# A re-ordered prologue, and folds, scans and maxima put elsewhere in the steps of a four-layer residual kernel

### What does this kernel compute?

```python
# x: [8, 512, 256]
def L0(x, W1, b1, v, type):            # masked pooling
    scores = tanh(x @ W1 + b1) @ v     # [8, 512]
    mask = prefix (l <= j) | postfix (l >= j) | cloze (l != j), by type of the sequence
    p = softmax(where(mask, scores[:, None, :], -1e30), axis=-1)
    return einsum('bjl,bld->bjd', p, x) / mask.sum(-1)
def L1(x, cat, W, b):                  # one 256x256 matrix per category
    return einsum('bti,bio->bto', x, W[cat]) + b[cat][:, None, :]
def L2(x, e, wi, wo, ...):             # 256 -> 1024 -> 256, common and expert LoRA (rank 16, factor 2)
    h = relu(x @ wi.T + 2*lora(x, common_wi) + 2*lora(x, expert_wi[e]))
    return h @ wo.T + 2*lora(h, common_wo) + 2*lora(h, expert_wo[e])
def L3(y, zX, zY, zR):                 # Laplacian with reflected edges, and a reaction term
    return zX * lap_x(y) + zY * lap_y(y) + zR * y * (1 - y)
x = x + L0(x); x = x + L1(x); x = x + L2(x); x = x + L3(x)
```

### What was edited?

In the prologue the loads of the third and fourth x go ahead of those of the LoRA factors, and the loads of the fifth to eighth x ahead of wo. The second projection stands beside the first scans in place of filler matmuls (keep_warm), its tanh ahead of the first exponentials; the pooling of sequence 0 is split in its own part and the carried part; the first rounding of p goes from ScalarE to VectorE; counts, folds, LoRA splits, x1 splits, the third score and the fourth projection change places. In the steps, folds 0 and 1 of the next sequence go ahead of the fourth hidden block, and weight sums on VectorE ahead of the carry and p splits. In step 0 the scans, the join and the block maxima are spread over VectorE's list; the spread of the maxima goes from the end of step 0 into step 1, with the carry sums and logits of sequence 2 behind it.

```diff
--- before.py
+++ after.py
@@ -265,19 +265,17 @@
             load_xn(0, 0)
             sp.wait_ge(s["ld_ids"], 16)
             load_mask(0)
+            load_xT(2)
+            load_xT(3)
             for raw, common_d in ((la_raw, la_common_d), (lb_raw, lb_common_d)):
                 sp.dma_start(raw[0:4 * RC, :], common_d).then_inc(s["ld_common"], 16)
             load_lora(0)
-            load_xT(2)
-            load_xT(3)
             load_wc(0, 0)
             sp.dma_start(wi[:, :, :], wi_d).then_inc(s["ld_wi"], 16)
+            for b in range(XR, B):
+                load_xT(b)
             sp.dma_start(wo[:, :, :], wo_d).then_inc(s["ld_wo"], 16)
-            load_xT(4)
-            load_xT(5)
-            load_xT(6)
             load_xn(1, 1)
-            load_xT(7)
             for b in range(1, B):
                 load_mask(b)
 
@@ -427,7 +425,7 @@
                 pe.matmul(xb[1][:, :], cb[:, CB_ID:CB_ID + P], diagmask[:, ds(n, 1), :].broadcast_to([P, J, P]),
                           start=False, stop=True).then_inc(s["logit_mm"], 1)
 
-            def pool_block(n, j):
+            def pool_own(n, j):
 
                 if j == 0:
                     pe.wait_ge(s["c_done"], n + 1)
@@ -436,14 +434,23 @@
                     pe.wait_ge(s["h_lo_done"], n + 1)
                     if isinstance(n, int) and n == 0:
                         pe.wait_ge(s["ones_done"], 2)
-                    if isinstance(n, int) and n in (0, 2):
-                        pe.wait_ge(s["coef_done"], group(n) + 1)
                 elif j > 1:
                     pe.wait_ge(s["x1_done"], J * n + j - 1)
                 cols = slice(j * P, (j + 1) * P)
                 split_matmul(xb[j % 2][:, 0:ND], p_hi[:, cols], p_lo[:, cols], h_hi[:, j, :], h_lo[:, j, :], True, False)
+
+            def pool_carried(n, j):
+
+                if j == 0 and isinstance(n, int) and n in (0, 2):
+                    pe.wait_ge(s["coef_done"], group(n) + 1)
+                cols = slice(j * P, (j + 1) * P)
                 pe.matmul(xb[j % 2][:, 0:ND], coef[group(n)][:, cols], cs[:, :], start=False, stop=True)\
                     .then_inc(s["num_mm"], 1)
+
+            def pool_block(n, j):
+
+                pool_own(n, j)
+                pool_carried(n, j)
 
             def turn(n, j):
 
@@ -546,38 +553,41 @@
                     pe.matmul(ob[:, 0, :], zeros[:, 0:P], zeros[:, :], start=True, stop=True)
 
             pe.wait_ge(s["warm_zero"], 1)
-            keep_warm(18)
+            keep_warm(15)
             pe.wait_ge(s["ld_w1"], 16)
             project(0)
             keep_warm(3)
             score_rows(0)
             score(0)
-            keep_warm(12)
+            keep_warm(3)
+            project(1)
             logits(0)
             spread_blocks()
             spread_rows()
+            score(1)
             carry_sums(0, 0)
-            project(1)
-            pool_block(0, 0)
-            pool_block(0, 1)
-            score(1)
-            fold(0, FOLDS[0])
+            for j in range(2):
+                pool_own(0, j)
+            for j in range(2):
+                pool_carried(0, j)
             pool_block(0, 2)
             pool_block(0, 3)
-            fold(0, FOLDS[1])
             for j in range(J):
                 turn(0, j)
+            fold(0, FOLDS[0])
+            fold(0, FOLDS[1])
             project(2)
             layer1(0)
+            project(3)
             fold(0, FOLDS[2])
             fold(0, FOLDS[3])
-            score(2)
-            project(3)
 
             def step(b, slot):
                 n = b + 1
                 hidden(b, 0)
                 first = isinstance(b, int) and b == 0
+                if first:
+                    score(2)
                 hidden(b, 1)
                 if first:
                     score(3)
@@ -586,8 +596,10 @@
                 else:
                     fold(b, FOLDS[6])
                     fold(b, FOLDS[7])
-                carry_sums(n, slot)
-                logits(n)
+                second = isinstance(b, int) and b == 1
+                if not second:
+                    carry_sums(n, slot)
+                    logits(n)
                 if first:
                     hidden(b, 2)
                     fold(b, FOLDS[6])
@@ -595,15 +607,20 @@
                     score_rows(1)
                     hidden(b, 3)
                     output(b, 0)
-                    output(b, 1)
                 else:
                     output(b, 0)
+                    if second:
+                        spread_maxima()
                     hidden(b, 2)
-                    output(b, 1)
+                output(b, 1)
+                fold(n, FOLDS[0])
+                fold(n, FOLDS[1])
+                if second:
+                    carry_sums(n, slot)
+                    logits(n)
+                if not first:
                     hidden(b, 3)
                 output(b, 2)
-                fold(n, FOLDS[0])
-                fold(n, FOLDS[1])
                 hidden(b, 4)
                 pool_block(n, 0)
                 pool_block(n, 1)
@@ -624,8 +641,6 @@
                 fold(n, FOLDS[5])
                 output(b, 6)
                 output(b, 7)
-                if first:
-                    spread_maxima()
 
             step(0, 1)
             step(1, 0)
@@ -661,8 +676,9 @@
                     cols = slice(l * P, (l + 1) * P)
                     act.activation(xb[1][:, cols], xb[1][:, cols], ACT.Exp,
                                    bias=scol[group(n)][:, l, ds(n, 1)]).then_inc(s["exp_done"], 1)
-                act.wait_ge(s["exp_done"], J * (n + 1))
-                act.activation(p_hi[:, :], xb[1][:, :], ACT.Copy).then_inc(s["p_hi_done"], 1)
+                if not (isinstance(n, int) and n == 0):
+                    act.wait_ge(s["exp_done"], J * (n + 1))
+                    act.activation(p_hi[:, :], xb[1][:, :], ACT.Copy).then_inc(s["p_hi_done"], 1)
 
             def round_carry(n):
 
@@ -767,6 +783,7 @@
             tanh(0)
             split_h(0)
             act.wait_ge(s["ld_cf"], 16)
+            tanh(1)
             exps(0)
             spread_e(0)
             spread_coef(0)
@@ -774,17 +791,16 @@
             round_coef(0)
             act.wait_ge(s["ld_common"], 2 * 16)
             round_lora(0, 0)
-            tanh(1)
             split_wc(0)
             round_lora(0, 1)
+            split_x1(0)
+            tanh(2)
             split_w(0, 0)
-            split_x1(0)
             split_w(0, 1)
-            tanh(2)
             bias_x2(0)
+            tanh(3)
             split_w(0, 2)
             split_w(0, 3)
-            tanh(3)
             split_h(1)
             spread_e(1)
 
@@ -800,8 +816,9 @@
                     split_w(b, 5)
                     round_lora(n, 0)
                     copy_rows()
-                if isinstance(b, int) and b == 1:
-                    round_coef(1)
+                    round_carry(n)
+                    exps(n)
+                    relu_hidden(b, 2)
                 split_w(b, 6)
                 split_w(b, 7)
                 if last:
@@ -809,11 +826,16 @@
                     for k in range(2, KF):
                         relu_hidden(b, k)
                     return
-                relu_hidden(b, 2)
+                if isinstance(b, int) and b == 1:
+                    spread_coef(1)
+                    spread_e(n)
                 if not first:
+                    relu_hidden(b, 2)
+                    if isinstance(b, int) and b == 1:
+                        round_coef(1)
                     linear(b - 1)
-                round_carry(n)
-                exps(n)
+                    round_carry(n)
+                    exps(n)
                 relu_hidden(b, 3)
                 round_lora(n, 1)
                 relu_hidden(b, 4)
@@ -833,9 +855,6 @@
                 bias_x2(n)
                 split_w(n, 4)
                 split_w(n, 5)
-                if first:
-                    spread_coef(1)
-                    spread_e(n + 1)
 
             step(0)
             step(1)
@@ -980,6 +999,11 @@
                 v.wait_ge(s["c_hi_done"], n + 1)
                 v.scalar_tensor_tensor(out=cs[:, :], in0=xb[0][:, 0:ND], scalar=cf[:, ds(n + CF_CLO, 1)],
                                        in1=cs[:, :].bitcast(F32), op0=ALU.mult, op1=ALU.add).then_inc(s["c_done"], 1)
+
+            def round_p_first():
+
+                v.wait_ge(s["exp_done"], J)
+                v.tensor_copy(p_hi[:, :], xb[1][:, :]).then_inc(s["p_hi_done"], 1)
 
             def split_p(n):
                 v.wait_ge(s["p_hi_done"], n + 1)
@@ -1001,9 +1025,10 @@
                                            in1=xn[:, ds(n & 1, 1), j, 0:D].rearrange("p o d -> p (o d)"), op0=ALU.mult,
                                            op1=ALU.add).then_inc(s["x1_done"], 1)
 
-            def split_lora(n, g):
-
-                for i, cols in enumerate(LORA[g]):
+            def split_lora(n, g, parts=range(2)):
+
```

(61 more changed lines are left out.)

### What did one profiled run look like?

How to read it: one execution, slowest core, us unless ns; L and a number is a source line. 1 busy time by engine, 2 the same in 40 slices (tenths; PEclk the granted TensorE clock), 3 DMA queues, 4 the chain that set the end, 5 groups by cost and what they waited for, 6 DMA issues and landing times.

```text
span 294.2 us, 4999 instructions
## 1 busy us (share of the span) xinstructions
PE 279.8 (95%) x1365; PEld 214.9 (73%) x1365; DVE 219.7 (75%) x357; ACT 170.9 (58%) x300; POOL 190.3 (65%) x159
## 2 busy tenths in 40 slices
PE   8988998997998999999999999999999999999995
PEld 3436576775786887788788878787878877888772
DVE  1759846994669796888778795979597968874565
ACT  2266676552775657755693569457765676455212
POOL 1414295558369945995499738993699459935802
PEclk9999999997999999999999999999999999999999
DMA  7999420150121413061216031412223130012012
GB/s 251 239 414 375 118 46 3 24 136 0 45 64 48 115 74 96 12 163 68 75 38 160 0 137 41 108 52 107 72 70 91 74 107 0 0 75 71 0 71 74
DMA packets 15687, 27.32 MB, mean 93 GB/s; under 512 B 4676, under 2 KB 9284, under 8 KB 15414
## 3 DMA queue, kind: packets, MB, share of 16 engines
q1 hardware_dynamic: 14804, 26.82, 30.6%
q10 hardware_dynamic: 866, 0.29, 0.4%
HBM read 19.23 MB, written 4.19 MB: 80 GB/s over the span
## 4 chain that ended last, share of the span: by engine, by line
PE 71%; DVE 13%; issue 8%; ACT 6%; DVEq 0%; ACTq 0%
PE rb L334 8%; PE rb L336 7%; PE rb L335 7%; PE ob L334 7%; PE ob L335 7%; PE ob L336 7%; PE xb L334 4%; PE xb L335 3%; PE xb L336 3%; DVE la L1009 3%; DVE lb L1009 3%; DVE w_sum L1032 3%; PE tb L491 3%; PE tb L457 2%; PE ob L546 2%
## 5 line engine op out<-in xcount | busy, mean ns | idle before, releaser
L1038 DVE SCALAR_TENSOR_TENSOR hid_lo<-rb,hid_hi 128x512 fp32r<-128x512 f32 x64 | 43.9, 685 | 33.3 <-ACT hid_hi L733 33.2
L1210 POOL TENSOR_TENSOR wo_lo<-w_sum,wo_hi 128x512 fp32r<-128x512 f32 x32 | 41.8, 1326 | 35.6 <-ACT wo_hi L740 35.6
L733 ACT ACTIVATE hid_hi<-rb 128x512 fp32r<-128x512 f32 x64 | 38.0, 594 | 45.0 <-PE rb L336 45.0
L1210 POOL TENSOR_TENSOR wi_lo<-w_sum,wi_hi 128x512 fp32r<-128x512 f32 x32 | 41.2, 1308 | 33.3 <-ACT wi_hi L740 33.3
L334 PE MATMUL ob<-hid_hi,wo_hi 128*128 128x512 f32 x128 | 52.1, 407 | 1.2 <-DVE hid_lo L1038 1.0
L334 PE MATMUL rb<-x_hi,wi_hi 128*128 128x512 f32 x128 | 50.6, 395 | 0.0
L335 PE MATMUL ob<-hid_lo,wo_hi 128*128 128x512 f32 x128 | 50.1, 392 | 0.0
L336 PE MATMUL ob<-hid_hi,wo_lo 128*128 128x512 f32 x128 | 50.0, 391 | 0.0
L336 PE MATMUL rb<-x_hi,wi_lo 128*128 128x512 f32 x128 | 49.9, 390 | 0.0
L335 PE MATMUL rb<-x_lo,wi_hi 128*128 128x512 f32 x128 | 49.9, 390 | 0.0
L334 PEld LDWEIGHTS ob<-hid_hi,wo_hi 128*128 128x128 f32 x128 | 24.1, 188 | 7.3 <-issue 2.6
(11 more groups left out here) (169 smaller groups left out, 570.3 us busy)
## 6 DMA issues: line engine op xcount, KB each, us to landing
scratch<-xT_dram SPq DMA_DIRECT2D x8, 512.0 KB, 8.5
xn<-xn_dram SPq DMA_DIRECT2D x8, 512.0 KB, 5.6
out_dram<-scratch SPq DMA_DIRECT2D x7, 512.0 KB, 2.6
x_next<-x SPq DMA_DIRECT2D x14, 224.0 KB, 2.5
la_raw<-la_expert_dram SPq DMA_DIRECT2D x8, 320.0 KB, 4.2
lb_raw<-lb_expert_dram SPq DMA_DIRECT2D x8, 320.0 KB, 5.0
wc_raw<-wc_dram SPq DMA_DIRECT2D x8, 256.0 KB, 2.6
wi<-wi_dram SPq DMA_DIRECT2D x1, 1024.0 KB, 10.8
```

The lines of the kernel that those rows point to most:

```text
L733: act.activation(hid_hi[:, k % 2, :], rb[k % 2][:, :], ACT.Relu).then_inc(s["hid_hi_done"], 1)
L1038: v.scalar_tensor_tensor(out=hid_lo[:, k % 2, :], in0=rb[k % 2][:, :], scalar=0.0, in1=hid_hi[:, k % 2, :].bitcast(F32), op0=ALU.max, op1= ...
L1210: pool.tensor_tensor(wfold(FOLDS[i], "lo"), w_sum[:, i % WS, :], wfold(FOLDS[i], "hi").bitcast(F32), ALU.subtract).then_inc(s["w_lo_done"], 1)
```

### How fast was the old version?

| | |
|---|---|
| median of 3 runs | 297.35 us (295.93 to 298.4) |
| profiled execution, its own time | 296.04 us |
| its span | 294.2 us |
| TensorE (PE) busy | 279.8 us, 95% of the span |
| VectorE (DVE) busy | 219.7 us, 75% |
| GpSimd (POOL) busy | 190.3 us, 65% |
| ScalarE (ACT) busy | 170.9 us, 58% |
| mean granted TensorE clock | 0.993 |
| first logits matmul starts | 15.72 us |
| first hidden matmul of step 0 starts | 36.56 us |
| third x (xT) issued, and landed | 7.8 us, 9.0 us later |
| wait of TensorE for the LoRA parts at 92.9 us (step 1) | 1.3 us |

### Faster or slower?

Change in run time: -0.64%.

| | before | after |
|---|---|---|
| median of 20 runs each | 297.68 us (295.32 to 300.22) | 296.0 us (293.43 to 299.2) |
| ratio to before | | 0.9936, 95% interval 0.9911 to 0.9962 |
| profiled execution, its own time | 296.04 us | 294.25 us (a second one: 298.42 us) |
| its span | 294.2 us | 292.4 us (296.6 us) |
| first logits matmul starts | 15.72 us | 15.31 us (18.08 us) |

The change gains 1.9 us by the ratio, where 5 us was forecast.

A forecast was written before the change was run, and what follows sets the result against it. TensorE was taken to bound the kernel (busy 30.66 of 31.00 us in a settled step). Gains of 2 us in the prologue, 2.7 in step 0 and 0.5 in step 1, together 5 us, gave 292.3 us, range 289.3 to 295.3.

The forecast's parts named there:

- the 2 booked for it: Prologue: reordered counts and LoRA parts, plus the second projection in place of fillers, estimated to gain 2 us net.
- The counts and the LoRA parts: Prologue, first logits to first hidden matmul: counts (1.03 us) move ahead, first LoRA parts (0.48 and 1.28 us) behind.
- the second projection (1.9 us) replaces fillers: Prologue: the second projection, 1.9 us of TensorE work, takes the place of filler matmuls, within the 2 us net.
- that risk (13 to 14.5 us for the landing): Prologue: x for the second projection may land only at 13 to 14.5 us, so logits may start no earlier.
- the wait of 2.3 us ahead of layer 1: Step 0: ends with VectorE's split of x1; goes once join and reduction move behind that split.
- the 3.2 forecast for them: Steps: 2.7 us gained in step 0 and 0.5 us in step 1.
- the wait of 1.0 us for hid_lo: Step 0: 1.0 us from a relu behind two weight roundings; the relu now goes ahead of them.
- 2.7 of 3.8 us: Step 0 and the first microseconds of step 1: 2.7 of TensorE's 3.8 us of idle time taken as gained.
- the 0.5 us booked for step 1: Step 1: 0.5 of the 1.3 us it waits for its LoRA parts taken as gained.
- The later steps: Steps after step 1: keep their 0.3 us of TensorE idle each, about unchanged.
- The strongest way to the other side: Every step: fourth hidden block's split queues behind two weight sums; 1.3 us in six steps, about 300.2 us; slower 0.06.

### Why was the prediction wrong?

Forecast were 5 us of gain, to 292.3 us; the kernel took 296.0 us, 0.9936 of before, a gain of 1.9 us. The direction was right, and so was the mechanism in the steps. Two things took the rest away: small VectorE work put at the seam of prologue and step 0, where it stretched beside GpSimd (about 3 us), and a prologue that gained about 0.4 us of the 2 booked for it. The steps by themselves gained more than forecast (4.3 us instead of 3.2); 0.4 and 4.3 less 3.1 make 1.6, near the 1.9 that was measured.

**The main cause: the seam.** The change puts the four reaction constants (of layer 3) at the end of VectorE's prologue and the filling of m3 (a tile that later logits read) at the start of step 0, right ahead of the first low part (hid_lo) that step 0 waits for. This is the first step of the prediction that failed: its sum has no term for these moves. In the trace of before they are 0.7 and 0.5 us of work. These are VectorE's rows, then GpSimd's, then the relu on ScalarE that the first low part needs, in a profiled execution of the changed kernel, of 294.25 us (start us, us, engine, line, op, out<-in):

```profile
37.49 0.15 DVE L941 TENSOR_TENSOR zc<-z 128x8 f32<-128x8 f32 x1
37.68 0.17 DVE L942 TENSOR_SCALAR zc<-zc 128x8 f32<-128x8 f32 x1
37.88 1.14 DVE L943 TENSOR_TENSOR zc<-zc,z 128x8 f32<-128x8 f32 x1
39.06 1.22 DVE L944 TENSOR_SCALAR zc<-z 128x8 f32<-128x8 f32 x1
40.31 2.55 DVE L907 CAST m<-blocked 32x512 bf16<-32x512 f32 x1
...
43.02 0.69 DVE L1063 SCALAR_TENSOR_TENSOR hid_lo<-rb,hid_hi 128x512 fp32r<-128x512 f32 x1
```

```profile
37.72 2.53 POOL L1248 TENSOR_TENSOR wo_lo<-w_sum,wo_hi 128x512 fp32r<-128x512 f32 x2 [2.95 <-ACT wo_hi L756]
40.21 2.37 POOL L1264 TENSOR_TENSOR h_lo<-xn,h_hi 128x1024 fp32r<-128x1024 f32 x1
```

```profile
39.29 0.58 ACT L749 ACTIVATE hid_hi<-rb 128x512 fp32r<-128x512 f32 x1
```

The instruction that started just ahead of GpSimd's first (37.68 us) took 0.17 us. The next three took 1.14, 1.22 and 2.55 us, for 8, 8 and 512 elements per partition, and each ended at, or up to 0.3 us behind, the end of a GpSimd instruction (two of 1.27 us, as 2.53 us for both, and one of 2.37). Where GpSimd is idle the same three take 0.17, 0.17 and 0.42 us. So the seam took 5.5 us and the first low part started 6.8 us behind the first hidden matmul; at 52.95 us TensorE still waits 1.2 us for a low part. At its usual lengths the same work would have ended at about 38.7 us (37.49 and 1.2 us; an estimate), before the relu was done (39.87 us), and held up nothing. The order of the starts mattered: with the new steps behind the old prologue the same filling started 0.02 us ahead of GpSimd, took 0.42 us, and it was GpSimd's pair that took longer, 2.81 us instead of 2.53:

```profile
38.95 0.42 DVE L896 CAST m<-blocked 32x512 bf16<-32x512 f32 x1
```

```profile
38.97 2.81 POOL L1227 TENSOR_TENSOR wo_lo<-w_sum,wo_hi 128x512 fp32r<-128x512 f32 x2 [5.06 <-ACT wo_hi L745]
```

The Trainium skill, page "SBUF — State Buffer", section "Who interferes with whom", says that VectorE and GpSimd share one port pair as an exclusive lock, for which whoever starts first holds up the other for the whole instruction; a copy or cast and a tensor_scalar (if their operands meet some conditions), and a tensor_tensor with both inputs in SBUF against a GpSimd instruction that reads SBUF, can be held up so. The traces agree, with 1.14 us for 8 elements behind GpSimd and 0.42 us for the filling ahead of it; the lock itself they don't show.

That the work at the seam is the cause was shown by moving just these two groups to an idle stretch of VectorE at 17 us: step 0 fell from 37.60 to 35.10 us, and the median from 295.49 to 292.36 us on the same chip (0.9856 of before, against 0.9953 for the changed kernel as it is). It also explains why the parts don't add up: the new steps behind the old prologue gained 4.3 us (293.04 us, 0.9854 of before), the new prologue with the old steps 0.4 (296.49 us, 0.9988), 4.7 in sum, but 1.9 together. With the old prologue the reaction constants stay at their old place, and the filling ran ahead of GpSimd. With the old steps the filling stays, and only the reaction constants stretch (1.14 and 1.22 us): TensorE idled 4.2 us in step 0 there, 0.4 us more than before.

**The prologue, forecast at 2 us, gained next to nothing.** With the old steps the new prologue measured 0.9988 of before (0.9946 to 1.0029). The counts and the LoRA parts did move off the chain from logits to hidden blocks, as said. The step that failed is "the second projection (1.9 us) replaces fillers". Fillers stand in a wait; to leave them out gains nothing. (The prologue of before has 33 of them, of which the change leaves out 12.) Before, this projection ran at 19.76 us, in the wait for the carry (the sums that block pooling takes over from earlier blocks). Taken from there with its score it left a hole: TensorE waits 1.1 us for the carry and 1.0 us for x1, the result of the pooling layer, in the changed kernel. In front it ties the first logits to the third and fourth x. The prediction saw that risk (13 to 14.5 us for the landing), but still booked the gain; in the execution of 294.25 us x landed at about 12.9 us and cost 0.2 us, in another profiled one, of 298.42 us, at 14.6 us. In the latter TensorE stood still for 1.9 us, then ran at the lower level; it rose, and behind the waits for the carry and for x1 it fell again. First TensorE's timeline of that execution (start us, us), then its busy time in the two stretches, with the granted clock as the third number from the end:

```profile
14.70 3.44 PE L343 MATMUL rb<-scratch,w 128*64 128x512 f32 x8 [1.87 <-DMA scratch<-xT_dram]
18.08 1.12 PE L419 MATMUL xb<-rowmax,sel_f 128*128 128x512 f32 x2
```

```profile
14.70:18.10 3.40, 3.40 (x9) 0.84 (x9) 2.15 (x7) 0.00 (x0) 0.00 (x0) 0.55 1.01 214
...
25.70:35.07 9.37, 8.65 (x26) 4.42 (x26) 7.42 (x13) 2.24 (x4) 1.07 (x1) 0.51 0.83 296
```

The projection took 3.44 us where 1.94 is usual, and in the second stretch the granted clock was 0.51 for 9.4 us, that is 1.2 instead of 2.4 GHz. With the second projection put back behind the carry sums, and all else as changed, the kernel took 293.03 us (0.9871 of before), and six runs lay within 0.74 us of each other, with a mean granted clock of 0.998 to 1.000 over the whole execution (0.977 to 1.000 in the twenty of the changed kernel). With only the fillers put back it took 295.08 us, 0.9936 of before, the same as without them. So the place of the projection, not the number of fillers, is what the prologue lost. The profiled executions show by what:

| profiled execution | first logits | first hidden matmul | between | granted clock between |
|---|---|---|---|---|
| projection put back | 15.55 us | 34.94 us | 19.4 us | 1.00 |
| new prologue, old steps | 18.03 us | 37.44 us | 19.4 us | 1.00 |
| fillers put back | 16.94 us | 36.78 us | 19.8 us | 0.91 |
| changed kernel, 294.25 us | 15.31 us | 36.24 us | 20.9 us | 0.84 |
| changed kernel, 298.42 us | 18.08 us | 40.46 us | 22.4 us | 0.77 |
| before | 15.72 us | 36.56 us | 20.8 us | 1.00 |
| old prologue, new steps | 17.18 us | 39.17 us | 22.0 us | 0.84 |

In rows two to five the hole is the same (waits of 1.1 and 1.0 us). Where the clock held, logits to hidden blocks took as long with the hole as with the projection in it: the projection's 1.9 us were moved, not saved. What is lost on top is the late x, which together with the lower clock right behind it moved the first logits by up to 2.5 us, and the lower clock behind the hole, which stretched what follows by up to 3.0 us. The lower clock is no mark of the new prologue alone, as the last row shows. How often either came in the executions that were not profiled, these runs don't show. With the seam's work moved away, new prologue and new steps together stood at 0.9856 of before, the new steps behind the old prologue at 0.9854: again nothing for the prologue. Nor were the 2 us all there: with the projection put back the hidden blocks start 1.6 us sooner than before, and 0.8 of that is the third score, which only moved into step 0.

**The clock was not in the sum at all.** The Trainium skill, page "TensorE: Matmul & The Clock Gate", section "What's actually happening", says that "the default state is throttled, and activity releases the throttle". The traces agree in so far as the clock fell only behind waits: in the changed kernel (294.25 us) at about 21 us, behind the wait of 1.1 us, to a mean of 0.60 from 22 to 29 us, and in step 0 of before to 0.57, behind the wait of 2.3 us ahead of layer 1. The latter shows in the trace of before:

```profile
66.00:68.20 2.20, 0.00 (x0) 0.02 (x1) 2.20 (x5) 0.56 (x1) 2.20 (x2) 0.97 0.00 0
68.20:72.00 3.80, 3.79 (x10) 3.03 (x11) 0.50 (x1) 0.69 (x1) 3.51 (x5) 0.57 0.00 0
```

Layer-1 matmuls that start every 0.23 us elsewhere started every 0.43 us there; the first eight intervals between their starts took 3.42 us, some 1.6 us more than at 0.23 (an estimate). So this wait cost more than its length. It did not everywhere: with the new prologue and the old steps the same wait of 2.3 us stood at the same place, and the clock stayed at 1.00. The clock is one reason why the new steps behind the old prologue gained 4.3 us instead of the 3.2 forecast for them (in step 0 of the profiled executions 5.6 us, of which 3.8 are waits and 1.8 busy time).

**Step 0: right in its mechanism.** It said that the wait of 2.3 us ahead of layer 1 goes with the join and the reduction of the maxima moved behind the split that ends it (the scan, join and reduction are 3.8 us in the trace of before, not the 3.2 it gave), that the wait of 1.0 us for hid_lo goes with a relu put ahead of two weight roundings, and that 2.7 of 3.8 us are gained. Layer 1 no longer waits, and with the old prologue TensorE was busy through all 33.8 us of step 0: all of the 3.8 us were gained. In the changed kernel a wait of 1.2 us for hid_lo is back, but it comes from the seam: with the seam's two groups of work moved away it is 0.3 us.

**Step 1 and the later steps.** Of the 0.5 us booked for step 1 nothing came: the wait for its LoRA parts fell from 1.3 to 0.7 us, but a new wait of 0.7 us for the exponentials of e, ahead of the carry sums, took it back, for the spread of the maxima now stands in that step. The later steps were forecast unchanged, and are: 30.5 to 31.1 us each in both kernels. The strongest way to the other side, 1.3 us per step from the weight sums ahead of the split of the fourth hidden block, did not show.

### What carries over to other kernels?

Before small VectorE work goes to a new place, look at what GpSimd runs there: here an instruction of 0.2 us that started behind a GpSimd instruction lasted until that one ended, and behind it stood what the next stage waits for. Useful work that takes the place of fillers gains only what it cost where it stood before; ask whether it was hiding a wait there. And a wait of TensorE of 1 to 2 us can cost more than its length through the clock: with the projection put back, which left the fewest waits ahead of the hidden blocks, six executions spread over 0.74 us, and with the seam cleared but those waits kept, six spread over 3.5 us (290.98 to 294.46). No run has both repairs; if their gains add, the kernel would take about 290 us (an estimate: 293.03 less 3.1).

### What was not expected of the hardware?

A VectorE instruction on 8 elements per partition took 1.14 to 1.22 us beside GpSimd, some seven times its 0.17 us. The landing of one and the same load of x moved between about 12.9 and 14.6 us from execution to execution of the same kernel; the execution with the late one started its hidden blocks 4.2 us later, some 2.8 us of it ahead of the first logits and the rest at the lower clock. And the granted clock fell to its lower level behind waits of only 1.1 to 2.3 us, in some executions and not in others: behind the same waits it stayed at 1.00 with the new prologue and the old steps.
